# Softmax attention of a vision tower: the four score units issued together, tanh ahead of gelu, variance products and row sums elsewhere in TensorE's order

**Profiler page.** How to read it: one execution, slowest core, us unless ns; L and a number is a source line. 1 busy time by engine, 2 the same in 40 slices (tenths; PEclk the granted TensorE clock), 3 DMA queues, 4 the chain that set the end, 5 groups by cost and what they waited for, 6 DMA issues and landing times. The chain is left out here.

```text
span 12898.9 us, 221391 instructions
## 1 busy us (share of the span) xinstructions
PE 9440.9 (73%) x62287; PEld 7052.5 (55%) x62287; DVE 7584.8 (59%) x19547; ACT 5808.5 (45%) x14503; POOL 5351.6 (41%) x6317
## 2 busy tenths in 40 slices
PE   6666666666666688888888788888878888872673
PEld 3455555555555466666666555555555555672442
DVE  8788888888888433333333577777753333337613
ACT  1454545454545344444444455555543333441521
POOL 3444444444444211111111688888851111110273
PEclk9788888888888788888988999999986666785687
DMA  2000000000000000000000000000000000010133
GB/s 82 3 3 3 3 3 3 3 3 3 3 3 3 9 8 8 8 8 8 8 8 8 2 0 0 0 0 0 0 1 0 0 0 0 27 49 0 24 55 95
DMA packets 122609, 142.67 MB, mean 11 GB/s; under 512 B 17063, under 2 KB 107687, under 8 KB 122407
## 3 DMA queue, kind: packets, MB, share of 16 engines
q1 hardware_dynamic: 89687, 106.23, 2.7%
q0 software_dynamic: 30976, 24.53, 1.4%
q10 hardware_dynamic: 1872, 11.08, 0.2%
HBM read 84.42 MB, written 57.36 MB: 11 GB/s over the span
## 5 line engine op out<-in xcount | busy, mean ns | idle before, releaser
L671 DVE TENSOR_TENSOR_SCAN mam_dB<-mam_dA,mam_dB 128x1360 f32<-128x1360 f32 x512 | 1623.3, 3190 | 29.6 <-DVE mam_dB L660 29.3
L520 PE MATMUL mam_py<-mam_dA,ident 128*128 128x338 f32 x4096 | 1267.6, 454 | 0.0
L590 ACT ACTIVATE mam_dA<-mam_delta,mam_A 128x338 f32<-128x338 f32 x2048 | 1010.4, 569 | 542.0 <-PE mam_py L520 540.8
L437 POOL TENSOR_TENSOR mam_dA<-mam_dB,mam_brow 128x1014 f32<-128x1014 f32 x256 | 552.7, 2159 | 1341.9 <-DVE mam_dB L671 1306.6
L520 PEld LDWEIGHTS mam_py<-mam_dA,ident 128*128 128x128 f32 x4096 | 737.8, 190 | 323.4 <-issue 30.0
L476 PE MATMUL mam_pa<-mam_u_,mam_wdt 128*128 128x169 f32 x1024 | 335.5, 508 | 704.9 <-DVE mam_u_ L628 704.9
L1735 ACT ACTIVATE top_ex<-top_psc,top_nm 128x169 f32<-128x169 f32 (+1 forms) x1408 | 494.8, 398 | 665.6 <-POOL top_nm L1610 665.5
L1617 POOL TENSOR_SCALAR top_left<-top_left 128x338 f32<-128x338 f32 (+1 forms) x768 | 763.8, 995 | 61.4 <-DVE top_left L1824 1.4
L583 ACT ACTIVATE mam_brow<-mam_pb 128x507 f32<-128x507 f32 x512 | 298.9, 584 | 1085.1 <-PE mam_pb L491 1085.1
L1812 DVE MAX8 top_m<-top_psc 128x8 f32<-128x169 f32 (+1 forms) x1408 | 413.0, 331 | 619.2 <-POOL top_ex L1624 603.6
L1651 PE MATMUL top_psc<-top_kk,top_qb 128*128 128x169 f32 (+1 forms) x2816 | 595.8, 332 | 151.4 <-ACT top_ex L1735 149.9
(11 more groups left out here) (487 smaller groups left out, 25792.1 us busy)
## 6 DMA issues: line engine op xcount, KB each, us to landing
tok_xo<-in_xoff SPq DMA_DIRECT2D x64, 196.0 KB, 2.4
moe_table<-gt_rows SPq DMA_DIRECT2D x13, 936.0 KB, 3.7
tok_xb<-in_xbase SPq DMA_DIRECT2D x64, 169.0 KB, 2.3
mamba_out<-mam_mo SPq DMA_DIRECT2D x128, 84.5 KB, 1.8
att_ma<-mamba_out SPq DMA_DIRECT2D x128, 84.5 KB, 1.9
att_mb<-mamba_out SPq DMA_DIRECT2D x128, 84.5 KB, 1.9
moe_acc<-gt_accs SPq DMA_DIRECT2D x13, 832.0 KB, 3.7
ln_x<-moe_acc SPq DMA_DIRECT2D x13, 832.0 KB, 6.4
```

The lines of the kernel that those rows point to most:

```text
L437: nc.gpsimd.tensor_tensor(dA[:, :, n0:n0 + n, 1:LT], dB[:, :, n0:n0 + n, 1:LT], across(brow[:, u, 0:n, :], 1, HALF), ALU.mult).then_inc(ai ...
L520: last = nc.tensor.matmul(py[:, 0:HALF, :], c.ident[:, :], dA[:, :, n_, 1:LT], start=(n_ == 0), stop=(n_ == S - 1))
L590: nc.scalar.activation(dA[:, :, n, 1:LT], delta[:, s], ACT.Exp, scale=A[:, n:n + 1]).then_inc(das["da"], 1)
L671: last = nc.vector.tensor_tensor_scan(flat(dB), flat(dA), flat(dB), 0.0, ALU.mult, ALU.add)
```

**Old kernel.**

| | us |
|---|---|
| median of 3 runs | 12928.18 (12914.89 to 12934.74) |
| profiled execution | 12900.66, span 12898.9 |
| TensorE busy in the whole span | 9440.9 (73%) |
| VectorE busy | 7584.8 (59%) |
| ScalarE busy | 5808.5 (45%) |
| GpSimd busy | 5351.6 (41%) |

**Task.**

```python
Q = (q_in @ wq_w + wq_b).reshape(b, S, HEADS, D_K)      # 8 heads of 16
K = (q_in @ wk_w + wk_b).reshape(b, S, HEADS, D_K)
V = (q_in @ wv_w + wv_b).reshape(b, S, HEADS, D_K)
scores = jnp.einsum('bqhd,bkhd->bhqk', Q, K) / np.sqrt(D_K).astype(np.float32)
w = jax.nn.softmax(scores, axis=-1)
out = jnp.einsum('bhqk,bkhd->bqhd', w, V).reshape(b, S, D_MODEL)
out = out @ wo_w + wo_b
attn_out = layer_norm(out + q_in, ln_g, ln_b)
...
x = x + attn_out
combined = jnp.concatenate([mamba_out, attn_out], axis=-1)
g = jax.nn.sigmoid(combined @ gate_w + gate_b)
fused = g * mamba_out + (1.0 - g) * attn_out
x = x + fused
xn3 = layer_norm(x, norm3_g, norm3_b)
ffn = jax.nn.gelu(xn3 @ ffn_w1 + ffn_b1) @ ffn_w2 + ffn_b2
x = x + ffn
```

**Modification.** All four units are issued by one call, with one wait and one increment of 4. On ScalarE the table of gelu is loaded by hand, and tanh comes ahead of gelu. The variance products `var` and `var3` go from the end of a turn to the start of the next, behind the output projection (`yield 0.0`). The sums of the exponentials (z = 1) are split off the products with V and stand behind the transposes of the maxima. The remaining numbers follow.

```diff
-def scores(m, s, pair):
-    for n in pair:
-        pe.wait_ge(u["ex"], u.now(m, n) - 4)
+def scores(m, s):
+    pe.wait_ge(u["ex"], u.now(m, 3) - 4)
     for x in range(2):
-        for n in pair:
+        for n in range(4):
             nc.tensor.matmul(sc[n][:, x * NT:x * NT + NT], qm[group(n), x, 0:P], kk[group(n), s, x, 0:NT], start=True, stop=True)
     for x in range(2):
-        for n in pair:
+        for n in range(4):
             last = nc.tensor.matmul(sc[n][64 * x:64 * x + 64, 2 * NT:T3], qm[group(n), x, P:W], kk[group(n), s, x, 0:NT],
                                     start=True, stop=True)
-    last.then_inc(u["s"], 2)
-
-def turned_scores(m, s, pair):
-    if pair[0] == 0:
-        old(pe, f["gelu"], m * 2 - 4)
+    last.then_inc(u["s"], 4)
+
+def turned_scores(m, s):
+    old(pe, f["gelu"], m * 2 - 4)
     for x in range(2):
-        for n in pair:
+        for n in range(4):
             nc.tensor.matmul(sc[n][:, x * NT:x * NT + NT], kk[group(n), s, x, 0:P], qt[group(n), x, :], start=True, stop=True)
     for x in range(2):
-        for n in pair:
+        for n in range(4):
             last = nc.tensor.matmul(sc[n][64 * x:64 * x + 64, 2 * NT:T3], kk[group(n), s, x, P:W], qt[group(n), x, :],
                                     start=True, stop=True)
-    last.then_inc(u["t"], 2)
+    last.then_inc(u["t"], 4)
...
         pe.wait_ge(r["mt"], m)
         nc.tensor.matmul(pp[:, 0:NT], cent[:, :], x1[:, :], start=True, stop=True).then_inc(r["xc"], 1)
-        yield 13.4
+    if k == 1:
+        yield 0.3
         pe.wait_ge(r["sq"], m + 1)
         nc.tensor.matmul(pp[:, 256:256 + NT], c.avg[:, :], sq[:, :], start=True, stop=True).then_inc(r["var"], 1)
-    if k == 1:
-        yield 1.5
+        yield 3.0
         pe.wait_ge(r["xn"], m + 1)
         nc.tensor.matmul(pp[:, 0:NT], wq[:, :], xn[:, s, :], start=True, stop=True)
         nc.tensor.matmul(pp[:, 256:256 + NT], wk[:, :], xn[:, s, :], start=True, stop=True).then_inc(r["qk"], 1)
-        yield 3.6
+        yield 4.6
         pe.wait_ge(r["q"], m + 1)
-        scores(m, s, (0, 1))
-        yield 4.5
+        scores(m, s)
+        yield 6.2
         nc.tensor.matmul(pp[:, 0:P], xn[:, s, 0:P], wv[:, :], start=True, stop=True)
         for x in range(2):
             last = nc.tensor.matmul(pp[64 * x:64 * x + KHI, P:2 * P], xn[:, s, P:], wv[:, :], start=True, stop=True)
         last.then_inc(r["v"], 1)
-        yield 5.1
-        scores(m, s, (2, 3))
-        yield 8.8
+        yield 9.2
         pe.wait_ge(u["max"], u.now(m, 3))
...
         pe.wait_ge(r["mt"], m + 1)
-        turned_scores(m, s, (0, 1))
-        yield 2.4
-        turned_scores(m, s, (2, 3))
-        yield 6.2
+        turned_scores(m, s)
+        yield 8.4
         pe.wait_ge(u["ex"], u.now(m, 3))
         pe.wait_ge(r["vkept"], m + 1)
         pe.wait_ge(r["at"], m)
         for z in range(2):
+            if z:
+                yield 9.7
             for x in range(3):
                 for j in range(4):
...
-        yield 1.3
+        yield 2.9
         pe.wait_ge(r["osq"], m + 1)
         nc.tensor.matmul(fa[:, 256:256 + NT], c.avg[:, :], osq[:, :], start=True, stop=True).then_inc(r["ovar"], 1)
-        yield 3.7
+        yield 6.0
         pe.wait_ge(r["aor"], m + 1)
         pe.wait_ge(r[f"mb{s}"], m * 8 + (24 if s else 16))
         nc.tensor.matmul(fa[:, 0:NT], wg[:, 0, :], mb[:, s, :], start=True, stop=False)
         nc.tensor.matmul(fa[:, 0:NT], wg[:, 1, :], aor[:, :], start=False, stop=True).then_inc(r["gate"], 1)
-        yield 11.2
+        yield 10.9
         pe.wait_ge(r["gd"], m + 1)
         pe.wait_ge(r["sum"], m + 1)
         old(pe, r["hs"], m - 1)
         nc.tensor.matmul(fb[:, 0:NT], cent[:, :], H(m), start=True, stop=False)
         nc.tensor.matmul(fb[:, 0:NT], cent15[:, :], sm[:, s, :], start=False, stop=False)
         nc.tensor.matmul(fb[:, 0:NT], cent05[:, :], gd[:, s, :], start=False, stop=True).then_inc(r["xc3"], 1)
-        yield 13.3
+    if k == 4:
+        yield 0.2
         pe.wait_ge(r["sq3"], m + 1)
         nc.tensor.matmul(fb[:, 256:256 + NT], c.avg[:, :], sq3[:, :], start=True, stop=True).then_inc(r["var3"], 1)
-    if k == 4:
-        yield 7.8
+        yield 7.2
...
-        yield 0.6
+        yield 1.6
...
-        yield 4.2
+        yield 5.8
...
-        yield 0.0
+        yield 1.0
         act.wait_ge(r["xn"], m)
         root(m, rs[:, :], "var", "ln", "rs", pp[:, 256:256 + NT])
     if k == 2:
         for n in range(4):
-            yield (1.4, 2.15, 3.6, 4.4)[n]
+            yield (2.2, 2.7, 3.2, 3.7)[n]
             act.wait_ge(u["t"], u.now(m, n))
...
         act.wait_ge(r["lnz"], m + 1)
         nc.scalar.activation(rz[:, :], rz[:, :], ACT.Exp, scale=-1.0).then_inc(r["rz"], 1)
     if k == 3:
-        yield 0.6
+        yield 1.8
         act.wait_ge(r["wo"], m + 1)
         nc.scalar.activation(osq[:, :], fa[:, 0:NT], ACT.Square, bias=cbo[:, :]).then_inc(r["osq"], 1)
-        yield 2.9
+        yield 4.5
         root(m, ors[:, :], "ovar", "oln", "ors", fa[:, 256:256 + NT])
-        yield 10.7
+        yield 8.6
         act.wait_ge(r["gate"], m + 1)
         old(act, r["gd"], m - 1)
         nc.scalar.activation(th[:, s, :], fa[:, 0:NT], ACT.Tanh, scale=0.5, bias=bg[:, :]).then_inc(r["tanh"], 1)
-        yield 13.5
+    if k == 4:
+        yield 0.3
         root(m, rs3[:, :], "var3", "ln3", "rs3", fb[:, 256:256 + NT])
-    if k == 4:
+        yield 7.3
+        nc.scalar.preload_act_table_set(GELU_SET)
         for n in range(2):
...
-        yield 5.1
+        yield 5.3
         act.wait_ge(r["f2"], m + 1)
         nc.scalar.activation(zsq[:, :], fb[:, 0:NT], ACT.Square, bias=cb2[:, :]).then_inc(r["zsq"], 1)
-        yield 6.2
+        yield 6.5
...
-        yield 4.6
+        yield 5.6
         largest(m, 0)
-        yield 5.3
         largest(m, 1)
-        yield 5.4
+        yield 6.9
         dve.wait_ge(r["v"], m + 1)
         old(dve, r["pv"], m - 1)
         dst = vlo[:, s, :].rearrange("p (x y) -> p x y", y=144)[:, :, 0:P]
...
             last = nc.vector.tensor_copy(vhi[p, s, :].rearrange("p (j x d) -> p x j d", x=2, d=16)[:, x],
                                          pp[p, P:2 * P].rearrange("p (j x d) -> p x j d", x=2, d=16)[:, x])
         last.then_inc(r["vkept"], 1)
-        yield 7.0
         largest(m, 2)
-        yield 7.8
         largest(m, 3)
-        yield 9.7
+        yield 10.1
...
```

More of the change, by code:

```diff
@@ L1036, in attention_stage @@
     D = 160
+    GELU_SET = "gelu_apprx_tanh_and_others"
     ctx = ExitStack()
@@ L1174, in steps @@
                     if k == 3:
-                        yield 3.6
+                        yield 5.7
                         pool.wait_ge(r["aor"], m + 1)
@@ L1179, in steps @@
                         nc.gpsimd.tensor_scalar(ao[:, :], aor[:, :], c.col("ang"), c.col("anb"), ALU.mult, ALU.add).then_inc(r["ao"], 1)
-                        yield 4.3
+                        yield 6.3
                         pool.wait_ge(r["ao"], m + 1)
@@ L1185, in steps @@
                         nc.gpsimd.tensor_tensor(sm[:, s, :], mb[:, s, :], ao[:, :], ALU.add).then_inc(r["sum"], 1)
-                        yield 10.5
+                        yield 9.5
                         pool.wait_ge(r["tanh"], m + 1)
@@ L1189, in steps @@
                         nc.gpsimd.tensor_tensor(gd[:, s, :], dd[:, s, :], th[:, s, :], ALU.mult).then_inc(r["gd"], 1)
-                        yield 12.6
+                        yield 12.3
                         pool.wait_ge(r["xcs3"], m + 1)
@@ L1414, in steps @@
                     if k == 1:
-                        yield 0.9
+                        yield 1.9
                         dve.wait_ge(r["rs"], m + 1)
@@ L1418, in steps @@
                         nc.vector.tensor_tensor(xn[:, s, :], xc[:, :], rs[:, :], ALU.mult).then_inc(r["xn"], 1)
-                        yield 2.3
+                        yield 3.4
                         dve.wait_ge(r["qk"], m + 1)
@@ L1450, in steps @@
                     if k == 2:
-                        yield 13.6
+                        yield 12.7
                         dve.wait_ge(r["rz"], m + 1)
@@ L1455, in steps @@
                     if k == 3:
-                        yield 3.0
+                        yield 5.3
                         dve.wait_ge(r["ors"], m + 1)
@@ L1460, in steps @@
                         nc.vector.scalar_tensor_tensor(aor[:, :], fa[:, 0:NT], cbo[:, :], ors[:, :], ALU.add, ALU.mult).then_inc(r["aor"], 1)
-                        yield 12.2
+                        yield 11.9
                         dve.wait_ge(r["xc3"], m + 1)
@@ L1464, in steps @@
                     if k == 4:
-                        yield 0.0
+                        yield 1.2
                         dve.wait_ge(r["rs3"], m + 1)
@@ L1469, in steps @@
                     if k == 5:
-                        yield 7.2
+                        yield 9.0
                         dve.wait_ge(r["zrs"], m + 1)
```

**Estimate beforehand.** TensorE was taken as the bound of the softmax attention stage. Per image 2.2 + 1.0 + 0.7 - 1.2 = 2.7 us, times 128 about 345 us, little lost elsewhere, gave 12,590 us, range 12,380 to 12,830.

**After the run.** The kernel now needs 4.7% less time.

The kernel after took 12316.79 us (median of 4 runs, 12312.60 to 12319.32) against 12921.53 us: a ratio of 0.9531, 95% interval 0.9514 to 0.9547.

A forecast was written before the change was run, and what follows sets the result against it.

The forecast's parts named there:

- tanh ahead of gelu: On ScalarE: removes most of TensorE's 1.2 us wait for the gated product, say 1.0 us an image.
- the score products: On TensorE: four units overlapping in four row groups cost about 1.5 us; two such calls save 2.2 us an image.
- the square: TensorE's 1.2 us wait: the output projection ahead of the variance products fills about 0.7 us an image.
- a longer wait ahead of the scores: TensorE waits about 1.9 us for four masked copies on VectorE, where 0.64 was seen: 1.2 us an image back.
- the three waits: TensorE's waits an image: 1.0 us saved at the gated product, 0.7 at the square, 1.2 lost ahead of the scores.
- The strongest rival: Four row groups don't overlap beyond two and scores wait for all four exponentials: 12,970 us; slower was given 0.07.

The follow-up runs named there:

- the pair order: Kernel after, with units 0 and 1 getting all their score products before 2 and 3 within each call, waits and places unchanged: 12816.03 us, ratio 0.9922.
- all three back: Kernel after, with tanh behind gelu, variance products at the end of a turn and row sums with the products with V: 12320.87 us, ratio 0.9543.

**Why the prediction was right or wrong.**

The direction was right and the size was not: 12,590 us were forecast with a range from 12,380, and 12,316.79 were measured. Two steps failed. The clock of TensorE was put at nothing, and it brought 1.4 us an image; and 1.0 us was credited to tanh ahead of gelu, which earned nothing in the new order. The sum was 2.2 us of an image for the score products, 1.0 for tanh and 0.7 for the square, less 1.2 for a longer wait ahead of the scores, 2.7 in all. Measured were 4.57 us of an image (21.64 to 17.07).

**The main cause.** Two things save 541 of the 605 us. The score products of all four units overlap in the four row groups of the array, and the products with V stand behind the first feed-forward product, so that they cover gelu and tanh. With only these two in the old kernel it took 12,380 us; with the four-unit calls alone 12,742. With the overlap alone undone in the new kernel (the same calls, two units at a time) it took 12,816 us, 499 more. The granted clock is part of both figures: it was 0.89 before, 0.87 with the four-unit calls alone, 0.99 with both, and 0.89 again with the overlap undone. The other 64 us were not separated by a run of their own. The wait for the square is 1.22 us an image in the kernel with only these two and gone in the kernel after, where 0.71 us for the attention output stand in its place; 0.5 us over 128 images would be 64 us (an estimate).

**The score products: mechanism right, size a little too small.** It was said that the four units of a call overlap in the array and cost about 1.5 us together, where two cost 1.3. Sixteen records took 0.86 us where eight had taken 0.84. At full clock a call of two units takes 1.29 us from its first start to its last end, and four of them 5.2, as the forecast had it; a call of all four takes 1.33, and two of them 2.7, where the forecast had 3.0. So the term is 2.5 us instead of 2.2. The groups' sums fell by 3.0 (5.87 to 2.84). They count the overlap of the two shapes twice and contain calls at the lower clock, so part of that fall belongs to the clock. The Trainium skill, TensorEngine Tiling (Array Packing), section Key Properties, says that different tiles of the array can load weights and multiply in parallel; with 32 rows to a unit the trace agrees, 16 records in 0.86 us in the mixed order, and 5.88 us an image once more when pairs follow each other.

**Tanh ahead of gelu: right wait, credit not earned.** The wait for the gated product, 1.2 us an image, did go, but the step that gave 1.0 us of it to tanh failed. With tanh put back behind gelu the kernel took 12,318.5 us, no more than after. What is enough to remove the wait is a change in TensorE's order that the prediction didn't price: the products with V went from place 6.2 to 8.4 and the first feed-forward product from 7.8 to 7.2, so the two changed places. That exchange added to the old order with the four-unit calls saved 362 us (12,742 to 12,380). Taken back in the new order, with tanh behind gelu, it cost 312 (12,321 to 12,633), and 1.20 us of wait for the gated product came back. Whether tanh ahead of gelu would have been enough without the exchange was not run; in the kernel after the gated product is ready 2.9 us ahead of its reader, so it may well have been. What is shown is that tanh adds nothing to the exchange.

**The variance products: an exchange of waits.** 0.7 us an image was forecast. The wait for the square went from 1.2 us to nothing, and 0.71 us for the attention output came, a gain of 0.5 us. But with the products put back the kernel took 12,316.3 us: the square then costs 0.69 us and the attention output nothing. So the move itself gained no time. The square is ready earlier by half a microsecond in all kernels with VectorE's new order, in which the copy of `xc3` goes ahead of that of `xc` (1.2 us of wait with the old order, 0.69 with the new one). That it is this swap was argued, not run.

**The wait ahead of the scores: right.** 1.9 us were forecast and 1.76 measured, against 0.64 before, 1.1 us back where the sum had 1.2.

**The clock: put at nothing, and the largest miss.** The sum had no term for it and gave no reason. The granted clock of the stage rose from 0.89 to 0.98, and the products that nobody touched became shorter: the second feed-forward product's records went from 358 to 306 ns on average. What that was worth is read from the images without a fall of the clock. One from the kernel before (start and end, length, busy time of TensorE, of its weight loads, of VectorE, ScalarE and GpSimd, then the granted clock):

```profile
5527.44:5547.27 19.83, 16.73 (x178) 13.10 (x176) 7.34 (x19) 10.66 (x25) 3.46 (x7) 1.00 0.04 9
```

And one from the kernel after:

```profile
5445.92:5462.75 16.83, 14.27 (x185) 11.45 (x182) 7.39 (x19) 10.18 (x23) 3.53 (x8) 1.00 0.04 10
```

From 4,500 to 6,300 us such images take 19.85 us on average before (18 images) and 16.68 after (79 images). All images take 21.64 and 17.07. So 3.2 of the 4.57 us would have come at full clock too, and 1.4 come from the clock, some 180 us over 128 images (an estimate). With 2.5 us for the score products, 0.6 for the three waits taken together (forecast at 0.5) and 1.4 for the clock the sum is 4.5, and the 1.9 us between forecast and result are accounted for but for 0.1. The strongest rival, that four row groups don't overlap beyond two, is refuted by the same 0.86 us.

**What to carry to other kernels.**

Where units use only part of the array's rows, interleave all of them in the order of issue: here the same instructions, two units at a time, took 5.88 us instead of 2.84, part of it through a clock of 0.89 instead of 0.98. When several numbers of an order change together, ask of each wait what TensorE does while the chain behind the wait runs; the piece with a name in the change's title need not be the one that covers it. If a covering piece and the named one were both moved, one run that undoes the named one shows only that it isn't needed. And give the clock a term of its own: the turns at full clock and the mean of all turns tell what it costs before the change, here 1.8 us of 21.64.

**What the runs showed of the hardware that was not expected.**

**The clock falls or stays with the order of work, at almost the same busy share.** TensorE was busy 86% of the stage before and 85% after, and its clock was 0.89 and 0.98. Over all ten kernels it is 0.96 to 0.99 in those six that have both the four units interleaved and the products with V behind the feed-forward product, and 0.87 to 0.89 in the four that lack one of them. In a single image the clock has two levels, 1.00 and 0.50 of 2.4 GHz. In the stage every fall, in all ten kernels, stands less than 3 us behind the end of a wait of TensorE. In the kernel before, from 4,500 to 7,000 us, 57 of 88 falls come about 1 us behind the wait of 0.7 us ahead of the scores, 20 come 1.9 us behind that for the gated product and 11 come 2.2 us behind that for the square. In the kernel after, from 4,500 to 6,300 us, all 26 come about 1 us behind the wait ahead of the scores, which is 1.7 to 1.8 us long there, and none behind the wait of 0.7 us for the attention output. One of them:

```profile
5495.66 0.86 PE L1209 MATMUL att_sc<-att_kk,att_qm 32*128 32x169 f32 x16 [1.81 <-DVE att_kk L1424]
```

The granted clock (third number from the end) ahead of it and behind it:

```profile
5494.00:5496.00 2.00, 0.34 (x8) 0.34 (x12) 1.83 (x5) 0.39 (x2) 0.00 (x0) 1.00 0.00 0
5497.00:5499.00 2.00, 2.00 (x20) 1.75 (x7) 1.28 (x2) 0.75 (x2) 0.90 (x2) 0.50 0.00 0
```

Falls behind the wait for the gated product are seen in the three kernels that have the products with V ahead, and in no other. The Trainium skill, TensorE: Matmul & The Clock Gate, Part 1, says that the clock has these two levels and that a monitor sets them by how busy TensorE has been; the two levels agree, and that the falls stand behind waits is in line with it. What stays open is the pair order: it has the same idle time of an image as the kernel after (2.5 us), and more busy time, and yet its clock is 0.89, with 84 falls in 84 images. No run separates its longer image from its half filled array.

**Small gains were paid back by the clock.** Five kernels took 17.07 us an image, and 12,316 to 12,321 us, though an image without a fall of the clock took 16.68 us on average in the kernel after, 16.90 with the variance products back, 16.60 with all three back and 16.42 with the sums joined. In these the clock fell 26, 13, 31 and 43 times in about 105 images; the fifth kernel, with tanh back, is like the kernel after in both (16.66 us at full clock, 26 falls). So "worth nothing" for the three moves is what the time says; at full clock the variance products' place is worth 0.2 us, the split of the sums costs 0.3, and tanh's place is worth nothing. Why the mean is the same to 0.01 us wasn't tested.
